# A token-mixing recurrence ahead of a mixture of experts: the recurrent part rebuilt in two stages, 512 tokens wide and four heads at a time

**Trace summary.** One profiled execution on the slowest core, in us unless ns is written; L12 is line 12 of the kernel. 1 busy time (PEld: TensorE's weight loads), 2 busy tenths in 40 slices (PEclk: granted clock), 3 DMA queues, 4 the chain that ended last, 5 costly groups with the idle time before them and its releaser, 6 DMA issues.

```text
span 4019.5 us, 49291 instructions; the slowest of 8 cores (3971.6 to 4019.5 us)
## 1 busy us (share of the span) xinstructions
PE 2549.5 (63%) x17857; PEld 1772.1 (44%) x17857; DVE 1277.0 (32%) x4013; ACT 824.1 (21%) x2142; POOL 341.3 (8%) x380
## 2 busy tenths in 40 slices
PE   2455322222222220055555999999999999999889
PEld 2111111111111010022213888888888888865566
DVE  5455454545454543344452000000000000022233
ACT  2000122222222225500001122222222122222212
POOL 1200000000000000000001111111111111101100
PEclk9676655555555555566666999999999999999999
DMA  6590699999999997900004999999999999966654
GB/s 158 56 112 0 73 110 110 112 112 111 110 111 112 111 110 106 116 27 16 16 21 135 323 334 339 331 325 323 330 321 327 312 304 320 334 213 207 215 185 147
DMA packets 97565, 716.82 MB, mean 178 GB/s; under 512 B 15159, under 2 KB 42631, under 8 KB 65040
## 3 DMA queue, kind: packets, MB, share of 16 engines
q0 software_dynamic: 55136, 643.19, 71.5%
q1 hardware_dynamic: 42192, 70.47, 5.3%
...
## 4 chain that ended last, share of the span: by engine, by line
PE 56%; DVE 23%; DMA 7%; issue 7%; ACT 6%; SPq 1%; DVEq 1%; another core or an unknown queue 1%; POOL 0%; ACTq 0%; POOLq 0%
PE ps L1012 16%; PE ps L1030 16%; PE ps L548 7%; PE ps L1133 5%; DVE arena L531 4%; DMA out<-arena 4%; PE ps L541 3%; DVE arena L534 3%; ACT arena L818 2%; DMA arena<-x 2%; PE ps L1153 2%; DVE arena L515 2%; PE ps L935 1%; PE ps L791 1%; DVE arena L743 1%
## 5 line engine op out<-in xcount | busy, mean ns | idle before, releaser
L1012 PE MATMUL ps<-arena 128*128 128x256 bf16 x5888 | 649.6, 273 | 16.6 <-DMA arena<-wexp,arena 11.8
L1030 PE MATMUL ps<-arena 128*128 128x256 bf16 x5888 | 646.5, 273 | 0.0
L1012 PEld LDWEIGHTS ps<-arena 128*128 128x128 bf16 x5888 | 577.0, 98 | 85.6 <-issue 17.6
L1030 PEld LDWEIGHTS ps<-arena 128*128 128x128 bf16 x5888 | 575.2, 98 | 66.2
L1048 ACT ACTIVATE arena<-ps,arena 128x256 bf16<-128x256 f32 x736 | 306.6, 470 | 991.4 <-PE ps L1012 952.5
L523 PE MATMUL ps<-arena 32*128 32x128 bf16 (+1 forms) x352 | 107.5, 327 | 411.4 <-DVE arena L531 320.0
L548 PE MATMUL ps<-arena 128*128 128x512 bf16 x768 | 276.9, 539 | 53.2 <-DVE arena L534 44.5
L791 PE MATMUL ps<-arena 128*32 128x32 bf16 (+3 forms) x256 | 51.7, 202 | 388.8 <-DVE arena L743 388.8
L1071 DVE COPY arena<-ps 128x256 f32<-128x256 f32 x184 | 78.2, 425 | 582.8 <-PE ps L1030 582.8
L982 POOL DMA_INDIRECT arena<-wexp,arena x184 | 172.4, 937 | 1042.3 <-PE ps L1030 542.2
L523 PEld LDWEIGHTS ps<-arena 32*128 32x128 bf16 x352 | 31.3, 98 | 491.9 <-issue 491.9
...
## 6 DMA issues: line engine op xcount, KB each, us to landing
...
```

The source lines that it names most:

```text
L1012: mm = P.matmul(m.bank(0, (fb // 2) % 2)[:, (fb % 2) * 256:(fb % 2 + 1) * 256], w[:, fi, c, :], m.xgT[b % 2][:, c, :], start=(c == 0), sto ...
L1030: mm = P.matmul(m.bank(2, t)[:, 0:256], m.H[b % 2][:, f, t * 128:(t + 1) * 128], w[:, f, :], start=(f == 0), stop=(f == 31))
```

**Timings so far.**

| | before |
|---|---|
| time, median of 3 runs | 4212.89 us (4021.76 to 4325.73) |
| profiled execution: its own time, and its span | 4021.0 us, 4019.5 us |
| spans of the 8 cores | 3971.6 to 4019.5 us |
| PE, DVE, ACT, POOL busy | 63%, 32%, 21%, 8% |

**Task.**

```python
xn = layernorm(x)                                   # (8, 2048, 1024)
# recurrent part
delta = shift_by_one_token(xn) - xn
z = tanh((xn + delta * mu_x) @ W_x1.T).reshape(B, T, 5, 32)
mus = einsum('blnr,dnr->blnd', z, W_x2.reshape(D, 5, 32)) + x_bias
r_mu, w_mu, k_mu, v_mu, g_mu = (mus[:, :, i] for i in range(5))
r = (xn + delta * r_mu) @ W_r.T                     # 512 = 4 heads x 128
w = tanh((xn + delta * w_mu) @ A_w.T) @ B_w.T + b_w # 512
k = (xn + delta * k_mu) @ W_k.T                     # 512
v = (xn + delta * v_mu) @ W_v.T                     # 1024 = 4 heads x 256
g = (xn + delta * g_mu) @ W_g.T                     # 1024
w = -exp(w)
def step(S, q, k, v, w):                            # for each head, over the tokens
    o = q @ (S + u[:, None] * outer(k, v))
    S = exp(w)[:, None] * S + outer(k, v)
    return S, o
o = groupnorm_per_head(o) * gn_weight + gn_bias
s = (o * silu(g)) @ W_o.T
# experts: 8 routed (top 2) and one shared, each 1024 -> 4096 -> 1024 with gelu
y = moe(xn)
out = x + s * silu(y)
```

**Patch.** Stage A now makes all five mixes for 512 tokens, `r`, `k` and the decays into SBUF, and the values and gates to DRAM (`v_d`, `g_d`); ScalarE takes the copies out of PSUM. Stage B goes through a chunk with all four heads in one instruction where it can, loads `Vc` and `Gc` of the chunk, three buffers deep, and does group norm and output projection of a chunk one or two chunks later. The third stage is gone. On the GpSimd queue all weights of stage A are loaded ahead of the casts, two casts come ahead of the wait for the end of stage A, and seven behind it.

```diff
+MIX = ("w", "r", "k", "v", "g")
 def pool_A(E, k, m, da):
-    for name, view in (("w_x1t", m.w_x1t), ("w_rt", m.w_rt), ("w_kt", m.w_kt), ("a_wt", m.a_wt)):
+    for name, view in (("w_x1t", m.w_x1t), ("a_wt", m.a_wt), ("w_rt", m.w_rt), ("w_kt", m.w_kt),
+                       ("w_vt", m.w_vt), ("w_gt", m.w_gt)):
...
+def v_mix(V, k, m, g, s):
+    xm, slot = m.xm[MIX_BUF[s]], MIX_N[s]
...
+    for c in range(NC_):
+        mb = m.musb[c % 2]
+        V.wait_ge(*k.last("v_A"))
+        V.scalar_tensor_tensor(mb, m.mus_bank(g, s, c), m.xbias[:, slot * NC_ + c:slot * NC_ + c + 1],
+                               m.dA[:, c, :], ALU.add, ALU.mult)._wait_ge(*k.at("mus", g, s, c)).then_inc(
+            *k.up("v_A", "mb", g, s, c))
+        V.tensor_add(xm[:, c, :], mb, m.xnT[:, c, g * 512:(g + 1) * 512])._wait_ge(*k.last("v_A")).then_inc(
+            *k.up("v_A", "xmix", g, s, c))
+def t_mus(P, k, m, g, s, c):
...
+    if n >= 3:
+        before = n - 3
+        P.wait_ge(*k.at("mb", before // 40, MIX[before // 8 % 5], before % 8))
+    P.matmul(m.mus_bank(g, s, c), m.w_x2[j][base:base + 32, c * 128:(c + 1) * 128], m.zt[j][base:base + 32, :],
+             start=True, stop=True).then_inc(*k.up("t_A", "mus", g, s, c))
 def t_A(P, k, m):
...
+        for i in range(4):
+            t_rows(P, k, m, g, "r", i, m.w_rt, 128)
+            t_mus(P, k, m, g, "k", 2 * i)
+            t_mus(P, k, m, g, "k", 2 * i + 1)
+        for i in range(4):
+            t_rows(P, k, m, g, "k", i, m.w_kt, 128)
+            t_mus(P, k, m, g, "v", 2 * i)
+            t_mus(P, k, m, g, "v", 2 * i + 1)
+        for i in range(8):
+            t_cols(P, k, m, g, "v", i, m.w_vt)
+            t_mus(P, k, m, g, "g", i)
+def a_stage(A, k, m, g, s, i):
+    n = (g * 2 + (s == "g")) * 8 + i
+    if n >= 5:
+        A.wait_ge(*k.at("vg_out", n - 5))
+    A.activation(m.vg[n % 5], m.out_bank(g, OUT0[s] + i), AF.Identity if s == "v" else AF.Silu)._wait_ge(
+        *k.at("out", g, OUT0[s] + i)).then_inc(*k.up("a_A", "evac", g, OUT0[s] + i))
+def pool_B(E, k, m, da):
+    E.wait_ge(*k.at("out", 3, OUT0["g"] + 7))
     E.dma_start(out=m.w_ot, in_=da["w_ot"].rearrange("(c p) m -> p c m", p=128)).then_inc(
         *k.dma("d_w_ot", "w_ot"))
...
+def sp_B(E, k, m, v_d, g_d, s_scr):
...
+            if n >= 3:
+                E.wait_ge(*k.at("sd", n - 3, 3))
+                E.wait_ge(*k.at("o", n - 3, 3))
+            E.dma_start(out=m.Vc[n % 3], in_=v_d[n * 128:(n + 1) * 128, :]).then_inc(*k.dma(f"d_Vc{n % 3}", "Vc", n))
+            if n >= 3:
+                E.wait_ge(*k.at("og", n - 3))
+            E.dma_start(out=m.Gc[n % 3], in_=g_d[n * 128:(n + 1) * 128, :]).then_inc(*k.dma(f"d_Gc{n % 3}", "Gc", n))
...
+def v_prepare(V, k, m, n):
+    j = n % 2
+    r, kk = m.rT[:, n], m.kT[:, n]
...
+    V.tensor_mul(m.rk[j], r, kk)._wait_ge(*k.last("v_B")).then_inc(*k.up("v_B", "rk", n))
+    V.wait_ge(*k.at("eh", n, 3))
+    V.tensor_mul(m.kh[j], kk, m.eh[j])._wait_ge(*k.last("v_B")).then_inc(*k.up("v_B", "kh", n))
...
+def v_B(V, k, m):
...
+    for ci in range(NCH + 1):
+        if ci + 3 < NCH:
+            v_exponents(V, k, m, ci + 3)
+        if ci + 1 < NCH:
+            v_prepare(V, k, m, ci + 1)
+        if ci < NCH:
+            v_out(V, k, m, ci)
+            v_state(V, k, m, ci)
+        if ci + 1 < NCH:
+            v_mask(V, k, m, ci + 1)
+        if ci >= 1:
+            v_norm_o(V, k, m, ci - 1)
+def t_B(P, k, m):
...
+    for ci in range(NCH + 2):
+        if ci < NCH:
+            t_state(P, k, m, ci)
+        if ci + 1 < NCH:
+            t_prepare(P, k, m, ci + 1)
+        if ci >= 2:
+            t_project(P, k, m, ci - 2)
...
                 pool_A(E, k, m, da)
                 pool_slots(E, k, m, tab)
-                pool_cast(E, k, da, wexp, range(0, 1))
+                pool_cast(E, k, da, wexp, range(0, 2))
                 pool_B(E, k, m, da)
-                pool_cast(E, k, da, wexp, range(1, 8))
-                pool_B2(E, k, m, da)
-                pool_cast(E, k, da, wexp, range(8, NE))
+                pool_cast(E, k, da, wexp, range(2, NE))
                 pool_b2(E, k, m, da)
                 pool_blocks(E, k, m, da, xn_d, wexp)
```

More of the change, by code:

```diff
@@ L182, in __init__ @@
[L182 to L209, removed]
+        self.rT = b(16384, NCH, HH, C)
+        self.kT = b(24576, NCH, HH, C)
+        self.w_x1t = b(32768, NC_, 160)
+        self.w_x2 = [b(34048 + j * D, D) for j in range(2)]
+        self.w_rt = b(36096, NC_, KD)
+        self.w_kt = b(40192, NC_, KD)
+        self.w_vt = b(44288, NC_, VD)
+        self.w_gt = b(52480, NC_, VD)
@@ new lines, in __init__ @@
+        self.a_wt = b(60672, NC_, 64)
+        self.b_wt = b(61184, KD)
+        self.dA = b(61696, NC_, 512)
+        self.xm = [b(65792, NC_, 512), b(69888, NC_, 512), f16(12048, NC_, 512)]
+        self.musb = [b(73984 + j * 512, 512) for j in range(2)]
+        self.t1w = b(75008, 512)
+        self.w_ot = b(32768, NC_, D)
+        self.gnw = b(40960, D)
+        self.gnb = b(41984, D)
+        self.Vc = [b(43008 + j * VD, VD) for j in range(3)]
+        self.Gc = [b(46080 + j * VD, VD) for j in range(3)]
@@ L211, in __init__ @@
+        self.S_bf = b(63488, VD)
+        self.o_bf = [b(64512 + j * VD, VD) for j in range(2)]
+        self.o_n = b(66560, VD)
+        self.og = [b(67584 + j * VD, VD) for j in range(2)]
+        self.ogT = b(69632, NC_, 128)
+        self.ub = b(70656, HH)
+        self.xr = [b(65792 + j * D, D) for j in range(4)]
+        self.wrt = b(69888, NC_, 8)
+        self.tri = b(69952, 256)
+        self.both = b(70208, NT + 1, 8)
         self.ring = [b(16384 + j * 8192, 8192) for j in range(NR)]
@@ L501, in pool_slots @@
         *k.dma("d_tokix", "tokix"))
[L507 to L516, removed]
@@ L519, in t_mus @@
[L519 to L535, removed]
@@ L538, in t_rows @@
[L538 to L549, removed]
+MIX = ("w", "r", "k", "v", "g")
+MIX_Z = {"r": (0, 0), "w": (0, 32), "k": (0, 64), "v": (1, 0), "g": (1, 32)}
+MIX_N = {"r": 0, "w": 1, "k": 2, "v": 3, "g": 4}
@@ L559, in pool_A @@
     E.dma_start(out=m.b_wt[0:64, :], in_=da["b_wt"][:, :]).then_inc(*k.dma("d_b_wt", "b_wt"))
[L562 to L589, removed]
@@ L690, in v_B, with v_delta @@
-def v_B(V, k, m):
-    V.wait_ge(*k.at("uu"))
+def v_delta(V, k, m, g):
+    t0 = g * 512
+    for c in range(NC_):
+        if g == 0:
+            V.tensor_scalar_mul(m.dA[:, c, 0:1], m.xnT[:, c, 0:1], -1.0)._wait_ge(*k.last("v_A")).then_inc(
+                *k.up("v_A", "delta0", c))
+            V.tensor_sub(m.dA[:, c, 1:512], m.xnT[:, c, 0:511], m.xnT[:, c, 1:512])._wait_ge(
+                *k.last("v_A")).then_inc(*k.up("v_A", "delta", g, c))
+        else:
+            V.tensor_sub(m.dA[:, c, :], m.xnT[:, c, t0 - 1:t0 + 511], m.xnT[:, c, t0:t0 + 512])._wait_ge(
+                *k.last("v_A")).then_inc(*k.up("v_A", "delta", g, c))
+    if g:
+        V.wait_ge(*k.at("out", g - 1, OUT0["k"] + 3))
+    for c in range(NC_):
+        V.scalar_tensor_tensor(m.xm[0][:, c, :], m.dA[:, c, :], m.small[:, c:c + 1], m.xnT[:, c, t0:t0 + 512],
+                               ALU.mult, ALU.add)._wait_ge(*k.last("v_A")).then_inc(*k.up("v_A", "xmu", g, c))
@@ new lines, in v_mix @@
+def v_mix(V, k, m, g, s):
+    xm, slot = m.xm[MIX_BUF[s]], MIX_N[s]
+    if s in ("r", "w"):
+        if g:
+            V.wait_ge(*(k.at("out", g - 1, OUT0["g"] + 7) if s == "r" else k.at("out", g - 1, OUT0["v"] + 7)))
+    else:
+        V.wait_ge(*(k.at("z", g, 1) if s == "k" else k.at("out", g, OUT0["w"] if s == "v" else OUT0["r"] + 3)))
+    for c in range(NC_):
+        mb = m.musb[c % 2]
[5 more added lines that the diff above has]
+            *k.up("v_A", "xmix", g, s, c))
@@ L692, in v_B, with v_A @@
+def v_A(V, k, m):
+    V.wait_ge(*k.at("mu_x"))
+    V.wait_ge(*k.at("xbias"))
+    V.wait_ge(*k.last("v_r"))
     for i in range(NT - 4, NT):
         V.wait_ge(*k.at("xn_out", i))
-    V.wait_ge(*k.at("masks"))
-    V.wait_ge(*k.at("kT", 3, 3))
-    V.wait_ge(*k.at("kp", 3, 3))
-    V.wait_ge(*k.at("ew", 3, 3))
-    V.memset(m.neg[0][:, 0:2], 0.0).then_inc(*k.up("v_B", "neg0"))
-    V.memset(m.neg[1][:, 0:2], 0.0).then_inc(*k.up("v_B", "neg1"))
-    for h in range(HH):
-        V.memset(m.S_fp[h], 0.0).then_inc(*k.up("v_B", "S0", h))
-        V.memset(m.S_bf[h], 0.0).then_inc(*k.up("v_B", "Sb", -1, h))
@@ L831, in pool_B2 @@
-def pool_B2(E, k, m, da):
-    E.wait_ge(*k.at("sdp", NCH - 1, HH - 1))
-    E.wait_ge(*k.at("Sb", NCH - 1, HH - 1))
-    E.dma_start(out=m.w_gt, in_=da["w_gt"].rearrange("(c p) m -> p c m", p=128)).then_inc(
-        *k.dma("d_w_gt", "w_gt"))
+    V.wait_ge(*k.at("xnT", NT - 1))
+    V.wait_ge(*k.at("gxp", 3))
+    V.wait_ge(*k.at("tab0"))
+    V.memset(m.nb[:, :, 0:1], 0.0).then_inc(*k.up("v_A", "nb0"))
+    for g in range(4):
+        v_delta(V, k, m, g)
+        v_mix(V, k, m, g, "w")
+        v_mix(V, k, m, g, "r")
+        V.wait_ge(*k.at("evac", g, OUT0["e"] + 3))
```

(292 more changed lines are left out.)

413 lines of the change are left out of this document (94 added, 319 removed).

**Predicted.** The prediction took the nine weight casts to bound the start of the expert blocks: 147 + 1360 = 1507 us, about 78 more for other traffic, so near 1590, plus 1854 for the rest gives 3440 us, range 3370 to 3550.

**After the run.** Faster: a run takes 3.6% less time than it did.

The changed kernel takes 3885.43 us (median of 4 runs, 3877.69 to 3982.46), beside 4122.34 us for the kernel before in the same comparison (median of 4 runs there, 4021.76 to 4325.73). The ratio to the kernel before is 0.9643, with a 95% interval of 0.9604 to 0.9681: faster by 3.6%, where 3440 us, a gain of some 15%, was forecast. (The ratio leaves out executions in which the cores of a die ran at a lower granted clock, so it isn't the quotient of the medians.) The profiled execution took 3885.19 us, its span 3883.7 us.

A forecast was written before the change was run, and what follows sets the result against it.

The forecast's parts named there:

- The work behind the start of the expert blocks: From the first gather of the expert blocks to the span's end: 1854 us, which the change doesn't touch.
- The recurrent part by itself: Ahead of the expert blocks: stage A's four groups take 330 to 400 us, stage B's 16 chunks 320 to 480.
- The recurrent part thus ends by about 950 us.: Stages A and B, ahead of the expert blocks, end by about 950 us, over 1100 us earlier; A near 460.
- runs on: Cast queue ahead of the blocks: second cast fills the idle time until 441.8 us; 147 + 1360 = 1507 us.
- The casts now set the start of the blocks.: At the start of the expert blocks: the nine weight casts, not the recurrent part, decide it; last lands near 1590 us.
- the 1590 us of the forecast: Ahead of the expert blocks: when the last weight cast lands, 1507 us plus about 78 us for other traffic.
- The contention that was priced: On the casts' DMA engines: 25 MB of `w_ot`, values, gates and projection output add about 78 us at 324 GB/s.
- The way it could end otherwise: Stage B waits over 106 us a chunk for loads behind casts; recurrent part ends past 2165 us, time about 4100.
- within 2%: Whole kernel: the time stays within 2% of the kernel before; chance 0.015.
- slower: Whole kernel: the changed kernel is slower than the one before; chance 0.015.

**Why the prediction was wrong.**

**The main cause.** The gain fell short (3885 us in place of 3440) because the small transfers that the change brings in (values and gates to DRAM and back, the output of each chunk) share the DMA engines with the weight casts, and each engine takes one packet of every queue in turn. A cast's packet has 32 KB and takes 4.7 us, and a small transfer has nine packets on each engine, so it lands after some 42.5 us, whether it has 128 or 256 KB. In 280 us under the first casts, the casts' queue and the queue of the small transfers moved 943 packets each. With the casts in 4 KB packets, and nothing else changed, the longest wait for a small store of stage A fell from 42.8 to 6.0 us and the time from 3885 to 3569. With only the output stores of stage B moved from SyncE's DMA queue to ScalarE's, the packets of the three queues were 1007, 1008 and 1008, and the time was 3766 us.

The Trainium skill (DMA: Bandwidth & Descriptors, Queues, rings and completion order) says that an engine goes round its queue rows and drains a whole packet, typically some 9 to 17 descriptors (one moves one contiguous run), from one before it switches. The trace agrees with the going round, but not with so large a turn: here a turn took a single row or completion write, and a transfer's nine took nine turns. Another section of that page of the Trainium skill (Issuing engines are not separate DMA queues) says that issuing from several engines saves only sequencer time; here it halved the time of a chunk, 171 to 88 us, and the measurement decides.

**The work behind the start of the expert blocks.** The prediction took 1854 us from the first gather of the expert blocks to the end, untouched by the change. This was right: it measured 1854.2 us.

**The recurrent part by itself.** It was put at 330 to 400 us for the four groups of 512 tokens of stage A, and at 20 to 30 us for each of the 16 chunks of stage B. Where no cast runs, a group takes 85 us (four of them 341) and a chunk 21 us. These terms were right.

**"The recurrent part thus ends by about 950 us."** This step failed. The engines' work was summed without the transfers between them. Under the first two casts, stage A ended at 750.6 us in place of 460; under the other seven, a chunk took 171 us, and about half of the chunks were done only after the last cast. The recurrent part ended near 2028 us.

**The casts' queue "runs on" without a hole.** This step failed for the same reason, and cost most. The change fills one idle stretch of the DMA engines (before, 304 to 458 us had no cast packet) and opens another: the seven later casts wait for the end of stage A, which waits for its stores behind the first two casts. The trace has no cast packet from 493 to 776 us, 283 us. With only the first two casts in short packets, this hole was 90 us, A ended 190 us earlier and the time fell to 3672.

**"The casts now set the start of the blocks."** This didn't hold: the last cast was over near 1873 us, and the last chunks took until 2029.5, 157 us more. Only with all casts in short packets did the blocks wait for the last cast, and there they began at 1711 us. Even that isn't the 1590 us of the forecast, since the first cast began 31 us later than assumed and a hole of 87 us remained.

**The contention that was priced.** The prediction added 78 us, for 25 MB of extra traffic, to nine casts of 151 us, in all 1438. (The named transfers make 27 MB, which at the same rate are 84 us.) The casts took 310 + 1097 = 1407 us, so this term was rather too large; part of the traffic moved while no cast ran. Bytes were counted where turns decide.

**The sum.** To the 1585 us at which the last cast was to land come 36 for its first packet at 183 us and not 147, 283 for the hole and 157 for the chunks behind the last cast, less 31 for the casts' length. This makes 2030 us, where the blocks began at 2029.5.

**The way it could end otherwise.** The prediction named it: stage B waiting for its loads behind the casts at each chunk, over 106 us a time, and a time of about 4100. The condition came true (171 us a chunk, of which the stores of the output took as large a part as the loads), though not the price, since such waits end with the last cast and the rest then runs at 21 us a chunk. What was wrong was its chance: "within 2%" and "slower", into which such a time would fall, got 3% together. Nothing in the trace of the kernel before spoke against it, for the queue of such transfers had no packet while a cast ran there. Beside the loads of the expert blocks it did have stores, but nothing waited for them, and their landing isn't shown.
